# Graph network kernel: another order of VectorE's work in the two message stages

## The chip, the cores and the metric

The kernel runs on one core of one Trainium2 chip. The metric is the device time of one execution in microseconds (us), the median over several runs. Lower is better. The core has five engines with queues of their own: TensorE (PE; its weight loads are shown apart as PEld), VectorE (DVE), ScalarE (ACT), GpSimd (POOL) and SyncE (SP). They are tied together by semaphores only.

## The reference

Four graph layers are applied one after the other to 12,500 nodes with 16 features and 400,000 edges, each followed by a residual and a layer norm. The edges are sorted by their target. The two layers that the change is about compute one message per edge and sum the messages at the edge's source:

```
# layer 1: message = silu(x[dst] (x) attr . W), summed by src
m = einsum('ei,ej,ijh->eh', x[col], edge_attr_8, W_msg_tp) * norm   # 16 x 8 products per edge
m = silu(m);  agg = segment_sum(m @ W_lin, row)
# layer 2: a two-sided "sheaf" layer: reflections of both ends of an edge
# layer 3: message = (attr @ kernel + bias) . x[dst], summed by src
transformed = einsum('eij,ej->ei', (edge_attr_16 @ kernel + bias).reshape(-1, 16, 16), x[dst])
aggregated  = segment_sum(transformed, src)
```

The kernel moves the multiplication by W_lin behind the sum.

## The kernel before

**Tiling.** The edges lie on 128 partitions. A chunk is 25 columns of edges (CW), so 3200 edges, and there are 125 chunks (NCH). `messages(...)` runs once for layer 1 ("first message stage", `finish1`) and once for layer 3 ("second message stage", `finish3`). `sheaf(...)` is the stage between them. Names that begin with msg_ are the tiles of either message stage.

**One chunk of a message stage.** VectorE spreads the node's row over its edges with 16 scans (`spread_own`, L1567, into the PSUM tile `own_ps`; 32 scans in the second message stage) and forms the outer products of a half chunk in one instruction (`multiply`, L1581, 13 and 12 columns; the halves are `parts`). TensorE takes the 25 columns in eight groups: it transposes a group (L1605, `msg_fps`), ScalarE copies it out (L1659, `msg_flip`), and TensorE multiplies it by the weights (L1616, `msg_mps`). After four groups a half chunk stands in PSUM (semaphore `multiplied`). VectorE then makes the messages of the half: in the first stage silu as product / (1 + exp(-product)). It scales the product (L2187, semaphore `asked`), ScalarE takes the exponential (L1663 for the first half, L1666 for the second, semaphore `said`), and VectorE adds one, takes the reciprocal (L2190) and multiplies (L2191). In the second stage it is one addition (L2313). The semaphore `done` counts finished halves.

**Two ways to sum by source.** The first `cp` columns of a chunk are scattered to their places in DRAM by GpSimd, one indirect DMA per column (L1533): 19 columns in the first message stage, 21 in the second (11 in the sheaf stage). They are summed later by a scan. GpSimd starts a half when `done` allows it. The remaining `cd` columns (6, 4 and 14) are summed by TensorE (`DirectSums`): VectorE turns the source into a quotient and a remainder by 8 and makes one compare mask per column (`hot_q`, L1410), a mask of eight (`hot8`, L1399, in SBUF), splits the message into three bf16 pieces, and multiplies the pieces with `hot8` (`left`, L1405). TensorE multiplies `left` by `hot_q` (L1427, 12 matmuls per column) two chunks later, in between the groups of that chunk.

**What sets the order.** Each engine's instructions are written out in order. On VectorE `both(now, before)` weaves two chunks: it spreads and multiplies chunk i+1 (now) and finishes chunk i (before). On ScalarE the first half's exponential stands behind the copy of group 5 of the same chunk, and the second half's behind the copy of group 1 of the next chunk. As a queue runs in order, what stands behind a waiting instruction waits too:

```
if exponential and g == 5:
    act.wait_ge(asked, 2 * i + 1)
    act.activation(work[0][:, :, :], work[0][:, :, :], ACT.Exp).then_inc(said, 1)
```

Message tiles are double: `post` waits before it writes a chunk's messages until the scatters of the chunk two before have landed (`scattered`). `sheaf` uses the same `DirectSums.vector`.

Of the kernel before, what the change touches and what calls it, by code (L numbers as in the profile page):

```python
# [5 lines left out]
P = 128  # L6
CW = 25
# [12 lines left out]
TOP_EXP = 85.0  # L20
# [111 lines left out]
def gnn_kernel(nc, x, src, dst, edge_attr_16, edge_attr_8, node_vec1,  # L132
# [74 lines left out]
    with root:  # L207
# [1142 lines left out]
        class DirectSums:  # L1350
# [4 lines left out]
            def __init__(self, name, cp, ctx):  # L1355
# [10 lines left out]
                self.hot8 = sb(f"{name}_dhot8", [P, CD, 8], BF16, ctx)  # L1366
# [6 lines left out]
                self.steps, self.keyed, self.hot, self.used, self.zero_set, self.let_in = (  # L1373
                    sem(f"{name}_d{n}") for n in ("steps", "keyed", "hot", "used", "zero_set", "let_in"))
# [11 lines left out]
            def vector(self, dve, i, b, turn, first, msg):  # L1386
                ch = self.chain
                ch.begin(i)
                if not (first and b < self.depth):
                    dve.wait_ge(self.used, self.cd * (i + 1 - self.depth))  # L1390
                left, hot_q = self.left[:, b], self.hot_q[:, b]
# [5 lines left out]
                ch.add(dve.tensor_copy(self.pieces[:, 0, :, :], msg[:, self.cp:CW, :]))  # L1397
                ch.link(dve.tensor_copy(self.k8[:, :], self.part[:, 1, :]))
                ch.add(dve.tensor_tensor(self.hot8[:, :, :], iota_8[:, :].unsqueeze(1).to_broadcast([P, self.cd, 8]),  # L1399
                                         self.k8[:, :].unsqueeze(2).to_broadcast([P, self.cd, 8]), ALU.is_equal))  # L1400
                ch.link(dve.tensor_tensor(self.rest[:, :, :], msg[:, self.cp:CW, :], self.pieces[:, 0, :, :], ALU.subtract))
                ch.link(dve.tensor_copy(self.pieces[:, 1, :, :], self.rest[:, :, :]))
                ch.link(dve.tensor_tensor(self.pieces[:, 2, :, :], self.rest[:, :, :], self.pieces[:, 1, :, :], ALU.subtract))
                for s_ in range(3):
                    last = dve.tensor_tensor(left[:, s_, :, :].rearrange("p t (k f) -> p t k f", f=D),  # L1405
                                             self.pieces[:, s_, :, :].unsqueeze(2).to_broadcast([P, self.cd, 8, D]),
                                             self.hot8[:, :, :].unsqueeze(3).to_broadcast([P, self.cd, 8, D]), ALU.mult)
                    ch.add(last)
                for t in range(self.cd):
                    dve.tensor_scalar(hot_q[:, t, :], iota_q[:, :], self.q[:, t:t + 1], None, ALU.is_equal  # L1410
                                      ).then_inc(self.hot, 1)

            def tensor_start(self, pe):
                pe.wait_ge(self.zero_set, 1)
                for n in range(4):
                    pe.matmul(self.acc[:, n, :], self.zero[:, 0:P], self.zero[:, :], start=True, stop=False,
                              skip_group_check=True)

# [50 lines left out]
        def messages(name, attr, fills, outer_of, weights, finish, cp, exponential=False):  # L1469
# [4 lines left out]
            lots = len(weights)  # L1474
            attr_v, ex_v = edges(attr), edges(ex32)
# [4 lines left out]
            with ExitStack() as ctx:  # L1480
# [10 lines left out]
                sums = DirectSums(name, cp, ctx)  # L1491
# [48 lines left out]
                def _(dve):  # L1540
# [5 lines left out]
                    def post(i, b, turn, first, h):  # L1546
# [5 lines left out]
                        dve.wait_ge(multiplied, G * i + 4 * h + 4)  # L1552
                        finish(dve, ch, 2 * i + h, msg[b][:, lo:hi, :],
                               msg_ps[h][:, 0:(hi - lo) * D].rearrange("p (t f) -> p t f", f=D), work[h],
                               bias[b][:, lo:hi, :] if bias else None, asked, said).then_inc(done, 1)
                        dve.wait_ge(done, 2 * i + h + 1)
# [808 lines left out]
```

## Time and profile before

| | us |
|---|---|
| median of 3 runs | 24690.48 |
| lowest and highest run | 24659.93 and 24719.64 |
| span of the profiled execution | 24659.6 |
| first message stage, first to last scatter | 9379.88 to 12917.80 |
| VectorE busy over the span | 16508.2 (67%) |
| GpSimd busy over the span | 17282.8 (70%) |
| TensorE busy over the span | 16181.2 (66%) |

The profiled execution has no other time than its span, which is 0.3 us under the shortest run; so nearly nothing lies around it. "Busy" is the sum of the durations of an engine's instructions. "Idle before" is put down to a releaser, the engine and line whose semaphore came last, or to "issue", where the profile shows nothing that was waited for. PEclk is the granted TensorE clock as a share of full speed.

### The profile page before, as it was taken

Reading aid. Unit: us, or ns where it says so; the run is one execution under the profiler, and the core shown is the slowest. Engines: PE = TensorE matmul, PEld = TensorE weight load, DVE = VectorE, ACT = ScalarE, POOL = GpSimd, SP = SyncE. Lnnn points to the kernel's source line nnn. Section 1 sums busy time; section 2 is a strip of 40 time slices with the busy share of each in tenths; the row PEclk is TensorE's granted clock in tenths of the full one; section 3 lists DMA queues with packets and bytes.
Section 4 is the critical chain, followed back from the end, with each engine's and each line's share of the span. In section 5 each row is a group of like instructions: output and inputs, shape, how many; then the busy total and the mean of one; then the engine's idle time right before and its main releaser. Section 6 shows DMA issues by size and latency. Waiting matters only on the chain. (4 is left out here: it accounts for less than half of the span.)

```text
span 24659.6 us, 360590 instructions
## 1 busy us (share of the span) xinstructions
PE 16181.2 (66%) x101303; PEld 11996.9 (49%) x101306; DVE 16508.2 (67%) x41461; ACT 4085.6 (17%) x8782; POOL 17282.8 (70%) x17318
## 2 busy tenths in 40 slices
PE   4211110366666636888874599999999946999993
PEld 3201110265555524555553355555555525777773
DVE  7679986288887825666663477777777754666664
ACT  0000000122222211111111111111111101222221
POOL 5777777577777756666662777777777765777774
PEclk8555555555555557888885799999999976999996
DMA  3211111011111101111111111111111120111112
GB/s 100 92 32 44 44 39 33 16 32 32 31 32 32 31 13 24 24 24 24 23 29 63 20 20 20 20 20 20 20 19 20 20 79 19 27 27 27 28 28 81
DMA packets 987740, 818.50 MB, mean 33 GB/s; under 512 B 576094, under 2 KB 891774, under 8 KB 978176
## 3 DMA queue, kind: packets, MB, share of 16 engines
q0 software_dynamic: 553728, 188.15, 6.1%
q1 hardware_dynamic: 340872, 293.56, 4.3%
q10 hardware_dynamic: 93024, 335.59, 3.5%
q14 instruction: 87, 0.71, 0.0%
q8 instruction: 29, 0.48, 0.0%
HBM read 418.06 MB, written 397.89 MB: 33 GB/s over the span
## 5 line engine op out<-in xcount | busy, mean ns | idle before, releaser
L1533 POOL DMA_INDIRECT msgs<-msg_msg,msg_pos x5000 | 4986.9, 997 | 2242.3 <-issue 1447.6
L1785 POOL DMA_INDIRECT sheaf_got<-table,sheaf_idx x3125 | 3299.2, 1056 | 952.7 <-issue 952.7
L1427 PE MATMUL sheaf_dps<-sheaf_dhotq,sheaf_dleft 128*128 x21000 | 3827.6, 340 | 0.0
L994 POOL DMA_INDIRECT gat_got<-table,gat_idx x3125 | 2963.1, 948 | 954.2 <-issue 952.1
L1427 PE MATMUL msg_dps<-msg_dhotq,msg_dleft 128*128 x15000 | 3002.9, 359 | 0.0
L1427 PEld LDWEIGHTS sheaf_dps<-sheaf_dhotq,sheaf_dleft 128*128 x21000 | 2107.9, 101 | 1501.7 <-issue 244.1
L1005 POOL DMA_INDIRECT ring<-table,src_all x2325 | 2216.6, 953 | 732.4 <-issue 708.0
L1336 PE MATMUL place_look_ps<-place_nexts,place_hot_at 98*128 98x128 f32 x5250 | 1716.5, 465 | 1160.8 <-DVE place_same L1241 976.1
L1605 PE MATMUL msg_fps<-ident,msg_outer 128*128 128x128 f32 x9375 | 1704.6, 296 | 953.3 <-ACT msg_flip L1659 919.2
L1659 ACT COPY msg_flip<-msg_fps 128x384 f32<-128x384 f32 (+1 forms) x3000 | 1473.0, 491 | 5020.6 <-PE msg_fps L1605 5015.2
L1427 PEld LDWEIGHTS msg_dps<-msg_dhotq,msg_dleft 128*128 x15000 | 1605.2, 111 | 1126.0 <-issue 376.5
L356 PE MATMUL hist_s_counts<-hist_s_hot_k,hist_s_hot_a 128*98 128x128 bf16 x3125 | 362.9, 314 | 2576.4 <-DVE hist_s_hot_k L309 2576.4
L1336 PEld LDWEIGHTS place_look_ps<-place_nexts,place_hot_at 98*128 98x128 f32 x5250 | 1355.9, 317 | 1428.2 <-DVE place_same L1241 1070.2
L1793 POOL DMA_INDIRECT msgs<-sheaf_msg,sheaf_pos x1375 | 1540.7, 1120 | 451.1 <-issue 451.1
L1072 DVE TENSOR_TENSOR_SCAN gat_acc<-gat_ex_out,gat_acc,gat_px 128x25 f32<-128x25 f32 x10000 | 1681.7, 245 | 8.8
L1605 PEld LDWEIGHTS msg_fps<-ident,msg_outer 128*128 128x128 f32 x9375 | 1118.9, 151 | 1152.9 <-ACT msg_flip L1659 1065.8
L1616 PEld LDWEIGHTS msg_mps<-w_edge,msg_flip 128*128 128x128 f32 x12500 | 1652.3, 202 | 9.3 <-issue 1.5
L1616 PE MATMUL msg_mps<-w_edge,msg_flip 128*128 128x16 f32 x12500 | 1617.5, 258 | 0.0
L356 PEld LDWEIGHTS hist_s_counts<-hist_s_hot_k,hist_s_hot_a 128*98 128x98 bf16 x3125 | 336.6, 203 | 2603.3 <-DVE hist_s_hot_k L309 2603.3
L1581 DVE TENSOR_TENSOR msg_outer<-msg_att,msg_ops 128x3328 f32<-128x3328 f32 x250 | 871.0, 3484 | 957.3 <-PE msg_fps L1605 957.0
L1919 ACT COPY sheaf_cat_t<-sheaf_cps 32x384 f32<-32x384 f32 x1000 | 480.8, 481 | 3729.9 <-PE sheaf_cps L1879 3719.9
L1410 DVE TENSOR_SCALAR sheaf_dhotq<-iota_q,sheaf_dq 128x1568 bf16<-128x1568 int16 x1750 | 1097.1, 700 | 0.0
(466 smaller groups left out, 29167.9 us busy)
## 6 DMA issues: line engine op xcount, KB each, us to landing
msg_ex<-ex SPq DMA_DIRECT2D x250, 400.0 KB
gat_sums<-gat_acc ACTq DMA_DIRECT2D x125, 675.0 KB, 3.1
msgs<-msg_msg,msg_pos POOLq DMA_INDIRECT x5000
tail_m<-msgs SPq DMA_DIRECT2D x21, 3000.0 KB
src_sums<-tail_acc ACTq DMA_DIRECT2D x21, 3000.0 KB, 16.6
gat_sums<-gat_acc ACTq DMA_DIRECT2D x125, 425.0 KB, 2.5
ring<-table,src_all POOLq DMA_INDIRECT x3125
ex<-zeros ACTq DMA_DIRECT2D x25, 2000.0 KB
```

Source lines behind the costliest of these rows:

```text
L994: pool.indirect_dma_start(got[b][:, j, :], None, table, bass.IndirectOffsetOnAxis(idx[b][:, j:j + 1], 0)).then_inc(gathered[b], 16)
L1005: pool.indirect_dma_start(ring[:, i % AHEAD, j, :], None, table, bass.IndirectOffsetOnAxis(src_all[:, c:c + 1], 0)).then_inc(gathered[i % ...
L1072: dve.tensor_tensor_scan(acc[b][:, :, c], ex_out[:, 0, h, :], px[:, h, f, :], acc[1 - b][:, CW - 1, c:c + 1], ALU.mult, ALU.add)
L1336: pe.matmul(self.look_ps[q][:, n * NK:(n + 1) * NK], self.hot_at[g][:, n, :], self.nexts[q][:, n, :], start=True, stop=False, skip_group_c ...
L1410: dve.tensor_scalar(hot_q[:, t, :], iota_q[:, :], self.q[:, t:t + 1], None, ALU.is_equal).then_inc(self.hot, 1)
L1427: last = pe.matmul(self.acc[:, n, 0:self.BQ], left, hot_q, start=False, stop=False, skip_group_check=True)
L1533: pool.indirect_dma_start(msgs, bass.IndirectOffsetOnAxis(pos[b][:, j:j + 1], 0), msg[b][:, j, :], None).then_inc(scattered[b], 16)
L1605: last = pe.transpose(flip_ps[:, k * P:(k + 1) * P], outer[g // 4][:, t - parts[g // 4][0], n * P:(n + 1) * P], ident[:, :])
L1616: last = pe.matmul(msg_ps[h][:, c * D:(c + 1) * D], flip[q][n][:, k * P:(k + 1) * P], weights[n], start=(n == 0), stop=(n == lots - 1), sk ...
L1659: act.copy(flip[q][n][:, 0:len(ts) * P], flip_ps[:, 0:len(ts) * P]).then_inc(copied, 1)
L1785: pool.indirect_dma_start(got[b][:, j, :], None, table3, bass.IndirectOffsetOnAxis(idx[b][:, j:j + 1], 0)).then_inc(gathered[b], 16)
L1793: pool.indirect_dma_start(msgs_2, bass.IndirectOffsetOnAxis(pos[b][:, j:j + 1], 0), msg[b][:, j, :], None).then_inc(scattered[b], 16)
```

## The change

The work of VectorE in a message stage is put into another order, and one tile moves from SBUF to PSUM. `finish` is split into `ask` (the scaled product for the exponential) and the rest. `DirectSums.vector` is split into `keys` (quotient, remainder, `hot8`, the compare masks) and `shares` (the pieces and `left`). The weave becomes: ask for the first half's exponential, spread and multiply the next chunk's first half, finish the first half, ask for the second half's, keys, finish the second half, multiply the next chunk's second half, shares. `hot8` lies behind `own` in the PSUM tile `own_ps`, as f32 rather than bf16, in the two message stages; in the sheaf stage it stays in SBUF, and there `keys` and `shares` follow each other. A new semaphore `lefted` counts finished `left` tiles; TensorE waits for it at the start of a chunk, and VectorE before it writes `hot8` and the messages again.

```
-            def vector(self, dve, i, b, turn, first, msg):
+            def keys(self, dve, i, b, turn, first):
...
+                if not (first and b == 0):
+                    dve.wait_ge(self.lefted, i)
...
                 ch.add(dve.tensor_copy(self.q[:, :], self.part[:, 0, :]))
-                ch.add(dve.tensor_copy(self.pieces[:, 0, :, :], msg[:, self.cp:CW, :]))
                 ch.link(dve.tensor_copy(self.k8[:, :], self.part[:, 1, :]))
-                ch.add(dve.tensor_tensor(self.hot8[:, :, :], iota_8[:, :].unsqueeze(1).to_broadcast([P, self.cd, 8]),
+                ch.add(dve.tensor_tensor(self.hot8, iota_8[:, :].unsqueeze(1).to_broadcast([P, self.cd, 8]),
                                          self.k8[:, :].unsqueeze(2).to_broadcast([P, self.cd, 8]), ALU.is_equal))
+                for t in range(self.cd):
+                    dve.tensor_scalar(hot_q[:, t, :], iota_q[:, :], self.q[:, t:t + 1], None, ALU.is_equal
+                                      ).then_inc(self.hot, 1)
+
+            def shares(self, dve, i, b, msg):
+                ch = self.chain
+                left = self.left[:, b]
+                ch.link(dve.tensor_copy(self.pieces[:, 0, :, :], msg[:, self.cp:CW, :]))
                 ch.link(dve.tensor_tensor(self.rest[:, :, :], msg[:, self.cp:CW, :], self.pieces[:, 0, :, :], ALU.subtract))
...
-                for t in range(self.cd):
-                    dve.tensor_scalar(hot_q[:, t, :], iota_q[:, :], self.q[:, t:t + 1], None, ALU.is_equal
-                                      ).then_inc(self.hot, 1)
+                last.then_inc(self.lefted, 1)
...
+                hot8 = own_ps[:, CW * D:CW * D + (CW - cp) * 8].rearrange("p (t k) -> p t k", k=8)
+                sums = DirectSums(name, cp, ctx, hot8)
...
+                    def ask_half(i, b, turn, first, h):
+                        dve.wait_ge(multiplied, G * i + 4 * h + 4)
+                        if not (first and b == 0):
+                            dve.wait_ge(done, 2 * i + h - 1)
+                        ask(dve, prod_of(h), work[h], asked)
+
+                    def finish_half(i, b, turn, first, h):
...
                             if not first:
                                 dve.wait_ge(scattered[b], 16 * cp * turn)
+                                dve.wait_ge(sums.lefted, i - 1)
+                        if exponential:
+                            dve.wait_ge(said, 2 * i + h + 1)
+                        else:
+                            dve.wait_ge(multiplied, G * i + 4 * h + 4)
...
                     def both(now, before):
+                        if before and exponential:
+                            ask_half(*before, 0)
                         if now:
                             spread_own(*now)
-                        for h in range(2):
-                            if now:
-                                multiply(*now, h)
-                            if before:
-                                post(*before, h)
+                            multiply(*now, 0)
                         if before:
-                            sums.vector(dve, *before, msg[before[1]])
+                            finish_half(*before, 0)
+                            if exponential:
+                                ask_half(*before, 1)
+                            sums.keys(dve, *before)
+                            finish_half(*before, 1)
+                        if now:
+                            multiply(*now, 1)
+                        if before:
+                            dve.wait_ge(done, 2 * before[0] + 2)
+                            sums.shares(dve, before[0], before[1], msg[before[1]])
...
                     def body(i, r, first):
+                        if not isinstance(i, int) or i > 1:
+                            sums.tensor_ready(pe, i - 2)
                         pe.wait_ge(outered, 2 * i + 1)
...
-                        sums.vector(dve, i, b, turn, first, msg[b])
+                        sums.keys(dve, i, b, turn, first)
+                        sums.shares(dve, i, b, msg[b])
```

VectorE's queue in the first message stage, kernel before, from the spreading of a chunk (msg_ops is `own_ps`) to the first of the steps behind the second half's messages; 208 elements are the first half, 192 the second:

```order
L1567 SCALAR_TENSOR_TENSOR msg_ops<-keep_d,msg_carry,msg_ex 128x25 x16
L1570 COPY msg_carry<-msg_ops 128x16
L1581 TENSOR_TENSOR msg_outer<-msg_ops,msg_att 128x1664
L2187 TENSOR_SCALAR msg_work<-msg_mps 128x208
L2189 TENSOR_SCALAR msg_work<-msg_work 128x208
L2190 RECIPROCAL msg_work<-msg_work 128x208
L2191 SCALAR_TENSOR_TENSOR msg_msg<-msg_mps,msg_work 128x208
L1581 TENSOR_TENSOR msg_outer<-msg_ops,msg_att 128x1536
L2187 TENSOR_SCALAR msg_work<-msg_mps 128x192
L2189 TENSOR_SCALAR msg_work<-msg_work 128x192
```

The same engine and stage in the changed kernel, from the first half's request (L2225, which was L2187) to the second half's:

```order
L2225 TENSOR_SCALAR msg_work<-msg_mps 128x208
L1592 SCALAR_TENSOR_TENSOR msg_ops<-keep_d,msg_carry,msg_ex 128x25 x16
L1595 COPY msg_carry<-msg_ops 128x16
L1606 TENSOR_TENSOR msg_outer<-msg_ops,msg_att 128x1664
L2228 TENSOR_SCALAR msg_work<-msg_work 128x208
L2229 RECIPROCAL msg_work<-msg_work 128x208
L2230 SCALAR_TENSOR_TENSOR msg_msg<-msg_mps,msg_work 128x208
L2225 TENSOR_SCALAR msg_work<-msg_mps 128x192
```

The request of either half stood directly ahead of the instruction that needs its exponential (L2189); now the scans and the outer product stand between them for the first half.

VectorE's queue in the first message stage, changed kernel, the rows that follow (the keys, the second half's messages, the next outer product, and the first step of the shares):

```order
L1396 TENSOR_SCALAR msg_dpart<-msg_dkey 128x6
L1397 TENSOR_SCALAR msg_dpart<-msg_dkey 128x6
L1399 CAST msg_dq<-msg_dpart 128x6
L1400 CAST msg_dk<-msg_dpart 128x6
L1401 TENSOR_TENSOR msg_ops<-iota,msg_dk 128x48
L1404 TENSOR_SCALAR msg_dhotq<-iota_q,msg_dq 128x1568 x6
L2228 TENSOR_SCALAR msg_work<-msg_work 128x192
L2229 RECIPROCAL msg_work<-msg_work 128x192
L2230 SCALAR_TENSOR_TENSOR msg_msg<-msg_mps,msg_work 128x192
L1606 TENSOR_TENSOR msg_outer<-msg_ops,msg_att 128x1536
L1411 CAST msg_dpieces<-msg_msg 128x96
```

The six compare masks (before L1410, last in the chunk) now stand ahead of the second half's messages, and the second outer product behind them; L1401 writes into msg_ops, the PSUM tile.

## Rows read from the trace of the kernel before

**Rows 1.** Busy time by stage: window, length, busy us (instructions), clock, DMA share, GB/s.

```profile
9800.00:12800.00 3000.00, 2437.04 (x15528) 1773.05 (x15526) 2025.02 (x4742) 471.27 (x1056) 2027.71 (x2004) 0.86 0.10 24
...
21000.00:24200.00 3200.00, 2945.22 (x21988) 2457.93 (x21988) 2149.92 (x5989) 873.23 (x1776) 2294.00 (x2331) 0.94 0.11 28
```

**Rows 2.** Timeline, one turn, first message stage: start, us, engine, line, [idle before].

```profile
11014.63 0.36 DVE L2187 TENSOR_SCALAR msg_work<-msg_mps 128x208 f32<-128x208 f32 x1
11015.02 0.38 ACT L1663 ACTIVATE msg_work<-msg_work 128x208 f32<-128x208 f32 x1 [7.01 <-DVE msg_work L2187]
...
11015.91 0.88 PE L1605 MATMUL msg_fps<-ident,msg_outer 128*128 128x128 f32 x3 [4.93 <-ACT msg_flip L1659]
...
11024.26 0.52 PE L1605 MATMUL msg_fps<-ident,msg_outer 128*128 128x128 f32 x3
...
11027.51 0.37 ACT L1666 ACTIVATE msg_work<-msg_work 128x192 f32<-128x192 f32 x1
...
11027.91 0.43 DVE L2189 TENSOR_SCALAR msg_work<-msg_work 128x192 f32<-128x192 f32 x1 [3.10 <-ACT msg_work L1666]
...
11030.00 4.14 PE L1427 MATMUL msg_dps<-msg_dhotq,msg_dleft 128*128 x24
...
11038.38 0.74 PE L1616 MATMUL msg_mps<-w_msg,msg_flip 128*128 128x16 f32 x6
```

**Rows 3.** Waits, 9800 to 12800: who <- whom, us in total, times, longest.

```profile
PE msg_fps L1605 <- ACT msg_flip L1659: 545.2, 105, 5.7
DVE msg_work L2187 <- PE msg_mps L1616: 542.4, 106, 6.0
...
POOL msgs L1533 <- DVE msg_msg L2191: 402.7, 135, 4.4
DVE msg_work L2189 <- ACT msg_work L1666: 329.3, 106, 3.1
```

**Rows 4.** Groups on GpSimd in the sheaf stage, 14100 to 19800.

```profile
L1785 POOL DMA_INDIRECT sheaf_got<-table,sheaf_idx x2863 | 3024.8, 1057 | 872.5 <-issue 872.5
L1793 POOL DMA_INDIRECT msgs<-sheaf_msg,sheaf_pos x1265 | 1418.0, 1121 | 385.5 <-issue 385.5
```

**Rows 5.** Groups of instructions, 9800 to 12800: count | busy us, mean ns | idle.

```profile
L1405 DVE TENSOR_TENSOR msg_dleft<-msg_dpieces,msg_dhot 128x768 bf16<-128x768 bf16 x318 | 285.7, 952 | 3.7
L1581 DVE TENSOR_TENSOR msg_outer<-msg_ops,msg_att 128x1664 f32<-128x1664 f32 x105 | 198.6, 1892 | 0.0
```

**Rows 6.** One line, L1533: duration ns min/median/max, first and last start.

```profile
L1533 POOL DMA_INDIRECT msgs<-msg_msg,msg_pos x5000: 963/969/1725, 9379.9 to 24285.8; - x193
```

**Rows 7.** Timeline of one turn: three scatters and the VectorE line beside them.

```profile
11032.18 2.70 DVE L1405 TENSOR_TENSOR msg_dleft<-msg_dpieces,msg_dhot 128x768 bf16<-128x768 bf16 x3
11032.41 1.57 POOL L1533 DMA_INDIRECT msgs<-msg_msg,msg_pos  x1 [0.30 <-issue]
...
11034.29 1.44 POOL L1533 DMA_INDIRECT msgs<-msg_msg,msg_pos  x1 [0.30 <-issue]
...
11039.85 1.07 POOL L1533 DMA_INDIRECT msgs<-msg_msg,msg_pos  x1 [0.31 <-issue]
```

**Rows 8.** Timeline of GpSimd: first and last scatter of the first message stage.

```profile
9379.88 0.99 POOL L1533 DMA_INDIRECT msgs<-msg_msg,msg_pos  x1 [23.47 <-DVE msg_msg L2191]
...
12916.83 0.97 POOL L1533 DMA_INDIRECT msgs<-msg_msg,msg_pos  x1 [0.30 <-issue]
```

**Rows 9.** GpSimd's scatters and the clock in two windows of the second message stage.

```profile
21250.00:21450.00 200.00, 146.49 (x149) 0.97 0.11 28
...
21850.00:22050.00 200.00, 138.81 (x141) 0.91 0.11 28
```

**Rows 10.** Busy time and clock in short windows of both message stages.

```profile
11044.00:11050.00 6.00, 5.38 (x23) 3.62 (x24) 3.85 (x4) 0.96 (x3) 2.27 (x3) 0.58 0.17 29
20650.00:20850.00 200.00, 189.29 (x1135) 161.06 (x1135) 116.68 (x325) 47.88 (x98) 124.27 (x126) 0.73 0.10 24
```

**Rows 11.** Timeline of TensorE right behind its wait, a turn later.

```profile
11045.29 1.30 PE L1616 MATMUL msg_mps<-w_msg,msg_flip 128*128 128x16 f32 x6
```

More of the change, by code:

```diff
@@ L1372, in __init__ @@
                 self.key_in = [sem(f"{name}_dkey_in{b}") for b in range(2)]
-                self.steps, self.keyed, self.hot, self.used, self.zero_set, self.let_in = (
-                    sem(f"{name}_d{n}") for n in ("steps", "keyed", "hot", "used", "zero_set", "let_in"))
+                self.steps, self.keyed, self.hot, self.lefted, self.used, self.zero_set, self.let_in = (
+                    sem(f"{name}_d{n}") for n in ("steps", "keyed", "hot", "lefted", "used", "zero_set", "let_in"))
             def load(self, sp, i, b, first):
@@ L1466, in both_sums, with messages @@
             ch.link(dve.tensor_tensor(seg[:, :, :], seg[:, :, :], settled["sums"][:, :, :], ALU.add))
-        def messages(name, attr, fills, outer_of, weights, finish, cp, exponential=False):
+        def messages(name, attr, fills, outer_of, weights, ask, finish, cp):
             de = attr.shape[1]
             lots = len(weights)
+            exponential = ask is not None
             attr_v, ex_v = edges(attr), edges(ex32)
@@ L1551, in post @@
                                 dve.wait_ge(scattered[b], 16 * cp * turn)
[L1552 to L1556, printed above, removed]
+                                dve.wait_ge(sums.lefted, i - 1)
[3 more added lines that the diff above has]
+                            dve.wait_ge(multiplied, G * i + 4 * h + 4)
+                        finish(dve, ch, msg[b][:, lo:hi, :], prod_of(h), work[h],
+                               bias[b][:, lo:hi, :] if bias else None).then_inc(done, 1)
                     def spread_own(i, b, turn, first):
@@ L1646, in _ @@
                     for i in (NCH - 2, NCH - 1):
+                        sums.tensor_ready(pe, i)
                         sums.tensor(pe, i, i % 2, 0, sums.cd)
@@ L1883, in body @@
                     def body(i, r, first):
+                        if not isinstance(i, int) or i > 1:
+                            sums.tensor_ready(pe, i - 2)
                         turn_group(i, 0, first)
@@ L1904, in _ @@
                     for i in (NCH - 2, NCH - 1):
+                        sums.tensor_ready(pe, i)
                         sums.tensor(pe, i, i % 2, 0, sums.cd)
@@ L2183, in outer_nodes_edges, with ask1, finish1 @@
                 return mine, att
-            def finish1(dve, ch, i, msg, prod, work, own, asked, said):
+            def ask1(dve, prod, work, asked):
                 dve.tensor_scalar(work[:, :, :], prod, -norm_msg, TOP_EXP, ALU.mult, ALU.min).then_inc(asked, 1)
-                dve.wait_ge(said, i + 1)
+            def finish1(dve, ch, msg, prod, work, own):
                 ch.link(dve.tensor_scalar(work[:, :, :], work[:, :, :], 1.0, None, ALU.add))
@@ L2310, in outer_edges_nodes, with finish3 @@
                 return att, mine
-            def finish3(dve, ch, i, msg, prod, work, own, asked, said):
+            def finish3(dve, ch, msg, prod, work, own):
                 return dve.tensor_tensor(msg[:, :, :], prod, own, ALU.add)
-            messages("msg3", edge_attr_16, 2 * D, outer_edges_nodes, [w[:, :] for w in w_edge], finish3, CP_3)
+            messages("msg3", edge_attr_16, 2 * D, outer_edges_nodes, [w[:, :] for w in w_edge], None, finish3, CP_3)
             renew_semaphores()
```

18 lines of the change are left out of this document (10 added, 8 removed).

## The prediction

> **What bounds the kernel now.** I read the busy time by stage first, then the waits, then one turn of the timeline. In the first message stage no engine is full: of 3000 us VectorE is busy 2025, TensorE 2437, GpSimd 2028 [rows 1]. A loop of waits sets the pace. GpSimd issued 2004 scatters there, 19 per chunk, so 105.5 chunks passed and a turn takes 3000 / 105.5 = 28.44 us.
>
> The loop stands in the timeline [rows 2]. VectorE asks for the first half's exponential at 11014.63, behind the sums, the scans and the outer product. ScalarE has waited 7.01 us for it, and as its queue runs in order, the copy of group 6 waits too; so TensorE stands still for 4.93 us. Only then can it finish the second half. VectorE waits for that at L2187 (542.4 us in 106 waits), asks for the second exponential, waits for it as well (329.3 us), because it stands behind the copy of the next chunk's group 1, and then does the sums alone [rows 3]. Each engine waits in turn for the next.
>
> How short could a turn be, engine by engine?
> - VectorE: 28.44 less its two large waits, (542.4 + 329.3) / 105.5 = 8.26, is 20.2 us [rows 1, 3].
> - TensorE: from the transposes at 11024.26 to the product that ends at 11038.38 + 0.74 is 14.86 us; left are group 7's transposes (0.52), two products (0.74 each) and 24 matmuls (4.14), together 6.14. So 21.0 us at full clock [rows 2].
> - GpSimd: a scatter takes 2027.71 / 2004 = 1.012 us in the mean [rows 1] and 0.305 us to the next one (1258.0 / 4128 in the sheaf stage, where it never waits for another engine [rows 4]). 19 times 1.317 is 25.0 us. The missing 3.4 us are its waits for VectorE, of which 402.7 us are listed [rows 3].
>
> So with the loop opened, GpSimd is the next bound.
>
> **The change part by part.** *First exponential asked for early.* The request now stands ahead of the scans and the outer product. ScalarE has it before it copies group 5 out or soon after, TensorE keeps going, and the finish finds the exponential ready. The 4.93 us of TensorE go. *Second exponential and the keys.* Between its request and its use now stand the keys with six compare masks; ScalarE needs TensorE's first two groups of the next chunk for it, whose outer product is already there. The 3.1 us of VectorE go. What is late next is the second outer product, now behind keys and finish. TensorE has its own first half to do meanwhile. Counting half of each engine's turn, 10.1 stand against 10.5 us, so no wait; were VectorE's stretch a third longer (13.5), the turn would be 24.0 us, still below GpSimd's.
>
> *Nothing added on VectorE.* Every instruction stays, with the same count. Its 20.2 us contain all of them; below GpSimd's pace it has 4 us to spare. That spare also covers the keys' load: it is started by the landing of the scatters two chunks back, as before, but its use moves ahead by about half a turn, so it may be waited for by a part of a DMA's time. If this cover were gone, the whole wait would count, 125 times.
>
> *New waits.* TensorE waits for `lefted` of chunk i-2 ahead of chunk i, with the whole chunk queued behind. Those shares end in VectorE's turn for chunk i-1's spreading, before the outer product that TensorE waits for anyway: nothing. VectorE's own `lefted` waits look at work that it finished earlier in its queue: nothing.
>
> *Mask of eight in PSUM.* L1405 reads it. With both inputs in SBUF it takes 952 ns for 768 elements; the outer product, with one input in PSUM, takes 1892 ns for 1664 [rows 5]. That is 1.24 and 1.14 ns an element, so the price lies between -0.08 and, if the PSUM instruction's fixed part were all extra, +0.1 us for each of three instructions; I take nothing, since VectorE has the spare. The Trainium skill (VectorE: DVE Perf Modes, "The perf-mode tier table") speaks against the move: a two-tensor operation in bf16 runs at twice the base rate from SBUF and only at the base rate with any PSUM operand. By that L1405 would double, at most 2.9 us on VectorE, a turn of 23.1 us there. The trace does not agree: 952 ns for 768 elements is no faster per element than the PSUM row.
>
> What the move can give lies on GpSimd. The median scatter takes 969 ns [rows 6], the mean 1012. In the turn shown, those that run beside L1405 take 1.57 and 1.44 us, another one 1.07 [rows 7]. So the excess of 19 x 0.043 = 0.82 us a turn sits mostly beside L1405. If it goes, a turn is 19 x (0.969 + 0.305) + 0.10 = 24.3 us. If it stays, 25.0. I take 24.3: the outer products, long VectorE instructions with one input in PSUM, have ordinary scatters beside them. The Trainium skill says why it should go (SBUF — State Buffer, "Who interferes with whom"): a VectorE instruction with two SBUF inputs contends with a GpSimd instruction that reads SBUF, one with a single SBUF input does not. By it the turn is 24.3, without it 25.0.
>
> *Sum, first message stage.* From first to last scatter it takes 9379.88 to 12917.80, 3537.9 us [rows 8]. 125 turns of 24.3 are 3039, a gain of 499. I take off 9 us, twice TensorE's wait of 4.9, for the first two turns, before the engines run ahead: 490.
>
> *Second message stage.* No exponential is asked for. 2331 scatters are 111 turns of 28.8 us; GpSimd's own share is 21 x (0.984 + 0.305) = 27.1, TensorE is busy 92% [rows 1]. The messages wait for TensorE's products, which nothing here makes earlier. Where the clock is 0.97 of full, 149 scatters pass in 200 us, at 0.91 only 141 [rows 9], so TensorE sets the pace. VectorE is busy 19.4 of 28.8 us and takes the moved steps in its pauses. Value nothing; ends: -220 us if GpSimd's 1.8 us a turn went, and +21 us if two more of the 200 us windows fell to 0.91.
>
> *Sheaf stage.* GpSimd runs without a pause: 3024.8 + 1418.0 + 1258.0 = 5700.8 of 5700 us [rows 4]. Only the order within the sums changes, with the mask still in SBUF. Its calls stand 443 us above 4128 medians; a tenth of that either way is 44 us. Value nothing.
>
> Own time: the span, 24659.6, less 490 is 24,170. The median of the runs lies 30.9 above the span, so I predict 24,200.
>
> **The rivals.**
> - *The excess stays (B).* Then 125 x 25.0 = 3128, the gain is 410 - 9 = 401: 24,289. For it: 1.07 beside another line; against: the rows beside L1405.
> - *TensorE sets the pace (C).* Its clock falls with the wait and is still 0.58 for 6 us after it [rows 10]; a product of six matmuls takes 1.30 us there [rows 11] against 0.74, a factor 1.76. At today's 0.86 in the mean (28% of the time at half) a turn would take 21.0 / 0.879 = 23.9, below 24.3. At 0.80 it takes 25.4: 3175 us, gain 354, so 24,336. Against: the wait that lets the clock fall goes.
> - *The loop stays closed (D).* Another link, such as the second outer product or the keys' load, takes the place of the waits in full: 24,690. Against: it would have to add 7 us to TensorE's 21.0.
> - *Slower (E).* A TensorE that is busy without pause is not granted the full clock: in the first 200 us of the second message stage it is busy 95% of the time at a clock of 0.73 [rows 10]. By the same factor a turn breaks even with 28.44 at a clock of 0.70; at 0.60 it takes 32.1 us, 125 x 3.7 = 460 more: 25,150. Against: the sustained 0.94 later in that stage [rows 1].
>
> **How the numbers follow.** The forecast (A) has 0.68, B 0.14, C 0.10, D 0.04, E 0.04. A, B and C are faster by over 0.2% (49 us, about what a measurement can tell), so faster 0.92, the same 0.04, slower 0.04. The range: A alone with every scatter at 969 ns and no start loss is 24,178, less 44 from the sheaf stage and a little from the second message stage: 24,110. Upwards it takes in B and C with the same 44 and 21 us: 24,420.
>
> **What would show it.** In the first message stage: GpSimd listed with no wait but "issue", 24.3 us a turn, some 12420 to 12430 as the end of its last scatter if the stage starts at 9380; mean scatter below 0.98 us. VectorE waiting at the first half's finish, for the scatters' landing, and no longer for L1663 or L1666; TensorE's wait for ScalarE below 1 us at a time. The second message stage at 28 to 29 us a turn and the sheaf stage, 36 calls a turn, at 49.7 us (5700 x 36 / 4128). I am wrong if GpSimd still waits for VectorE in each turn, or if the clock there falls below 0.8.

## The result

| | before | changed |
|---|---|---|
| median, us (4 runs each) | 24676.3 | 24089.24 |
| lowest and highest run | 24659.93, 24719.64 | 24073.29, 24094.29 |
| ratio | | 0.9753 [0.9734, 0.9772] |
| span of the profiled execution | 24659.6 | 24071.5 |

The change is 587 us faster. 24,200 was predicted with 24,110 as the low end, so the sign and the mechanism of the first message stage came as forecast, and the time fell 21 us below the range. Executions in a slower state, some 6% longer at a lower TensorE clock, are left out of the medians and ratios; the profile of e3 is of one, so only its first message stage is read. Where the 588.1 us between the two spans came from, by the first and last instruction of each stretch in the two profiles (a plus is a gain):

| stretch | before, us | changed, us | gain |
|---|---|---|---|
| start to first scatter of the first message stage | 9379.9 | 9386.4 | -6.5 |
| first message stage, to the first load of its tail | 3553.2 | 3057.3 | +495.9 |
| tail, to the first gather of the sheaf stage | 818.7 | 819.2 | -0.5 |
| sheaf stage, first gather to last scatter | 6242.1 | 6212.0 | +30.1 |
| to the first product of the second message stage | 641.4 | 653.4 | -12.0 |
| second message stage, first to last product | 3634.8 | 3553.7 | +81.1 |
| from there to the end | 389.5 | 389.5 | 0 |

Up to the end of the first message stage 489.4 us were gained, where 490 were forecast. The other 98.7 us come from later stretches, for which nothing was forecast: 81.1 from the second message stage and, with the 12.0 lost behind it, 18.1 from the sheaf stage.

### The profile page after: what moved, and what is told of

The parts are those of the page before. It is cut to its first block and busy times, and to the rows that moved or that the text cites. A ratio compares the mean times of both kernels' runs of the same rounds, so it can differ in the third digit from the quotient of the medians.

```text
span 24071.5 us, 361200 instructions
## 1 busy us (share of the span) xinstructions
PE 15948.4 (66%) x101306; PEld 11824.1 (49%) x101306; DVE 16446.5 (68%) x41461; ACT 4107.4 (17%) x8782; POOL 17145.2 (71%) x17318
## 5 line engine op out<-in xcount | busy, mean ns | idle before, releaser
L1546 POOL DMA_INDIRECT msgs<-msg_msg,msg_pos x5000 | 4878.9, 976 | 1776.8 <-issue 1504.8
L1438 PE MATMUL msg_dps<-msg_dhotq,msg_dleft 128*128 x15000 | 2879.6, 348 | 2.1 <-DVE msg_dleft L1416 2.1
L1005 POOL DMA_INDIRECT ring<-table,src_all x2325 | 2217.5, 954 | 733.1 <-issue 707.6
L1694 ACT COPY msg_flip<-msg_fps 128x384 f32<-128x384 f32 (+1 forms) x3000 | 1474.8, 492 | 5043.7 <-PE msg_fps L1637 5042.3
L1637 PE MATMUL msg_fps<-ident,msg_outer 128*128 128x128 f32 x9375 | 1666.6, 291 | 393.7 <-ACT msg_flip L1694 287.1
L1648 PEld LDWEIGHTS msg_mps<-w_edge,msg_flip 128*128 128x128 f32 x12500 | 1620.3, 199 | 8.5 <-issue 0.2
L1648 PE MATMUL msg_mps<-w_edge,msg_flip 128*128 128x16 f32 x12500 | 1589.6, 256 | 0.0
L1637 PEld LDWEIGHTS msg_fps<-ident,msg_outer 128*128 128x128 f32 x9375 | 1101.2, 149 | 601.2 <-ACT msg_flip L1694 424.9
L386 POOL DMA_INDIRECT ring<-table,src_all x800 | 755.0, 944 | 432.8 <-issue 272.2
```

Source lines behind the costliest of these rows:

```text
L1005: pool.indirect_dma_start(ring[:, i % AHEAD, j, :], None, table, bass.IndirectOffsetOnAxis(src_all[:, c:c + 1], 0)).then_inc(gathered[i % ...
L1438: last = pe.matmul(self.acc[:, n, 0:self.BQ], left, hot_q, start=False, stop=False, skip_group_check=True)
L1546: pool.indirect_dma_start(msgs, bass.IndirectOffsetOnAxis(pos[b][:, j:j + 1], 0), msg[b][:, j, :], None).then_inc(scattered[b], 16)
L1637: last = pe.transpose(flip_ps[:, k * P:(k + 1) * P], outer[g // 4][:, t - parts[g // 4][0], n * P:(n + 1) * P], ident[:, :])
L1648: last = pe.matmul(msg_ps[h][:, c * D:(c + 1) * D], flip[q][n][:, k * P:(k + 1) * P], weights[n], start=(n == 0), stop=(n == lots - 1), sk ...
L1694: act.copy(flip[q][n][:, 0:len(ts) * P], flip_ps[:, 0:len(ts) * P]).then_inc(copied, 1)
```

## The profile after

Lines moved: the scatter L1533 is now L1546, the request L2187 is L2225, L2189 to L2191 are L2228 to L2230, `multiply` L1581 is L1606, the transposes L1605 are L1637, the products L1616 are L1648, ScalarE's copy L1659 is L1694, its exponentials are L1698 and L1701, `left` L1405 is L1416, L2313 is L2352.

Busy time of the changed kernel in the first and second message stage (length; PE, PEld, DVE, ACT, POOL busy us with counts; clock; DMA share; GB/s), against [rows 1]:

```profile
9800.00:12300.00 2500.00, 2292.25 (x15083) 1659.26 (x15082) 1953.24 (x4626) 476.65 (x1027) 1904.94 (x1952) 0.92 0.12 28
...
20230.00:23580.00 3350.00, 3074.07 (x23403) 2577.22 (x23402) 2251.74 (x6390) 930.09 (x1892) 2419.14 (x2481) 0.96 0.11 28
```

1952 scatters are 102.7 turns of 19, so a turn takes 24.33 us (before 28.44, forecast 24.3). A scatter takes 1904.94 / 1952 = 0.976 us in the mean (before 1.012). The clock rose from 0.86 to 0.92. The second message stage went from 28.8 to 3350 / (2481 / 21) = 28.36 us a turn.

Waits of the changed kernel, 9800 to 12300 (us in total, times, longest), against [rows 3]:

```profile
POOL msgs L1546 <- issue: 589.3, 1933, 0.3
DVE msg_work L2228 <- DMA msgs<-msg_msg,msg_pos: 489.9, 103, 5.2
...
PE msg_mps L1648 <- DVE msg_msg L2230: 130.2, 91, 2.5
...
PE msg_fps L1637 <- DVE msg_outer L1606: 61.2, 48, 1.6
PEld msg_fps L1637 <- ACT msg_flip L1694: 28.9, 191, 0.2
...
POOL msgs L1546 <- DVE msg_msg L2230: 5.8, 19, 0.3
```

The four waits of the old loop are all but gone. GpSimd's time between two scatters is its own 0.305 us; its waits for VectorE add up to 5.8 us, where they had been 402.7. VectorE waits 4.8 us a turn for the landing of scatters: the wait points back at GpSimd, as it should where GpSimd sets the pace. TensorE had waited 5.2 us at a time for ScalarE before its transposes; of this only the 0.15 us at a time of its weight loads are left. Two small waits of TensorE for VectorE are new, and neither reaches GpSimd.

One turn of the changed kernel (start, us, engine, line, what it does, idle before), against [rows 2] and [rows 7]:

```profile
11005.88 2.68 DVE L1416 TENSOR_TENSOR msg_dleft<-msg_dpieces,msg_ops 128x768 bf16<-128x768 bf16 x3
...
11006.27 0.97 POOL L1546 DMA_INDIRECT msgs<-msg_msg,msg_pos  x1 [0.30 <-issue]
...
11007.54 0.96 POOL L1546 DMA_INDIRECT msgs<-msg_msg,msg_pos  x1 [0.31 <-issue]
...
11008.49 0.36 DVE L2225 TENSOR_SCALAR msg_work<-msg_mps 128x208 f32<-128x208 f32 x1
...
11008.77 3.00 DVE L1592 TENSOR_TENSOR_SCAN msg_ops<-keep_d,msg_carry,msg_ex 128x25 f32<-128x25 f32 x16
...
11008.88 0.38 ACT L1698 ACTIVATE msg_work<-msg_work 128x208 f32<-128x208 f32 x1 [1.68 <-DVE msg_work L2225]
...
11011.92 1.89 DVE L1606 TENSOR_TENSOR msg_outer<-msg_ops,msg_att 128x1664 f32<-128x1664 f32 x1
...
11018.76 0.27 DVE L2228 TENSOR_SCALAR msg_work<-msg_work 128x208 f32<-128x208 f32 x1 [4.96 <-DMA msgs<-msg_msg,msg_pos]
```

The request (11008.49) now stands ahead of the scans and the outer product; the exponential is ready 9.5 us before L2228 uses it, and ScalarE had waited 1.68 us where it had waited 7.01. The two scatters beside L1416 take 0.97 and 0.96 us, where 1.57 and 1.44 stood beside L1405.

The price of the mask in PSUM, from the groups of the same stretch (count, busy us, mean ns, idle), against [rows 5]:

```profile
L1416 DVE TENSOR_TENSOR msg_dleft<-msg_dpieces,msg_ops 128x768 bf16<-128x768 bf16 x309 | 276.3, 949 | 3.6
```

949 ns against 952: nothing.

First and last scatter of the stage, against [rows 8]:

```profile
9386.45 1.00 POOL L1546 DMA_INDIRECT msgs<-msg_msg,msg_pos  x1 [25.96 <-DVE msg_msg L2230]
...
12427.38 0.96 POOL L1546 DMA_INDIRECT msgs<-msg_msg,msg_pos  x1 [0.30 <-issue]
```

12428.34 - 9386.45 = 3041.9 us, against 3537.9: 496 less.

## The experiments

My theory: the gain is that of the first message stage alone, made of the early request (the loop opens) and of the mask in PSUM (the scatters run undisturbed); the rest of the 588 us belongs to single executions and not to the change. The main rival: the new order also serves the second message stage, some 80 us. In the stage lengths below (us, one profiled execution each), the stages are bounded as in the table above. All kernels but the one before have the new counter `lefted`.

| kernel | ratio, 95% interval | first message stage | sheaf stage | second message stage |
|---|---|---|---|---|
| before (profile) | 1 | 3553 | 6242 | 3635 |
| changed | 0.9753 [0.9734, 0.9772] | 3057 | 6212 | 3554 |
| e1, change in the first stage only | 0.9778 [0.9744, 0.9813] | 3055 | 6218 | 3650 |
| e2, change in the second stage only | 0.9983 [0.9965, 1.0001] | 3557 | 6218 | 3569 |
| e3, mask in SBUF | 0.9828 [0.9794, 0.9861] | 3166 | | |
| e4, mask only | 0.9979 [0.9962, 0.9995] | 3564 | 6215 | 3623 |
| e5, request only | 0.9822 [0.9799, 0.9844] | 3145 | 6217 | 3582 |
| e6, request put back | 0.9903 [0.9877, 0.9929] | 3332 | 6207 | 3653 |
| e9, changed kernel again | 0.9803 [0.9781, 0.9825] | 3054 | 6204 | 3614 |
| e12, request and mask | 0.9791 [0.9773, 0.9810] | 3051 | 6215 | 3569 |
| e10, changed, TensorE filled | 0.9780 [0.9767, 0.9794] | 3055 | 6206 | 3615 |
| e11, e1, TensorE filled | 0.9780 [0.9767, 0.9793] | 3057 | 6215 | 3569 |
| e8, changed, 18 scatters | 0.9722 [0.9704, 0.9740] | 2898 | 6207 | 3590 |

### e1_first_only and e2_third_only: one message stage at a time

e1 uses the new order and the PSUM mask in the first message stage and the old order with the mask in SBUF elsewhere, e2 the same in the second stage:

```
-    run_turns_woven(dve, NCH, both)
+    run_turns_woven(dve, NCH, both_old if name in ('msg3',) else both)     # e2: ('msg1',)
-    sums = DirectSums(name, cp, ctx, hot8)
+    sums = DirectSums(name, cp, ctx, None if name in ('msg3',) else hot8)  # e2: ('msg1',)
```

> The change in the first message stage alone; the second message stage and the sheaf stage keep the order and the SBUF mask of the kernel before. If the whole 490 us of the first message stage stand alone and the other two stages owe what they gained to the change in them: 24,676 - 490 = about 24,186, first message stage from first to last scatter about 3045 us, second message stage about 3635 us, sheaf stage about 6240 us. If the second message stage's gain of about 70 us is only TensorE's clock falling less often in that execution, whatever the order: its length lies anywhere between 3555 and 3635 us, and the median near 24,090 to 24,190.

> The change in the second message stage alone; the first message stage and the sheaf stage as before. If the new order or the mask there is worth 70 us: about 24,605, second message stage about 3560 us with at most two windows of 200 us at a clock of 0.91 or less. If not: 24,676 within 30 us, and six or seven such windows. First message stage 3538 us with either.

e1 has the gain within its interval: a median of 24159.53 us, and its fastest run, 24068.77, is as fast as the changed kernel's (24073.29). e2 is worth 0.17% with an interval that ends at 1.0001. The profiles pull the other way, 3650 us in the old order of e1, more than either guess had, and 3569 in the new one of e2. Two single executions did not settle what the second stage gains.

### e3_mask_sbuf and e4_mask_only: the mask of eight

e3 is the changed kernel with the mask in SBUF; e4 is the old order with the mask in PSUM.

```
-    sums = DirectSums(name, cp, ctx, hot8)
+    sums = DirectSums(name, cp, ctx, None)        # e3: the mask in SBUF again
```

> The changed kernel with the mask of eight back in SBUF as bf16 in both message stages; its order is kept. If the two-input VectorE instruction holds GpSimd up: mean scatter back at about 1.01 us in the first message stage, a turn of 25.0 us, 125 x 0.7 = 88 us more than the changed kernel, about 24,175. If the order alone makes the gain and GpSimd's calls do not care: 24,090. In the second message stage TensorE sets the pace, so no more than 10 us there by either.

> The kernel before with nothing but the mask of eight in PSUM in the two message stages (and the counter that TensorE waits for). As the loop of waits sets the pace in the first message stage, GpSimd's calls get shorter (mean 0.975 us) and its waits longer: no gain there, within 15 us. If the second message stage's gain comes from the mask: 70 us less, 24,605; if not, 24,676.

e3's windows (columns as above) and one turn of its timeline:

```profile
9800.00:12300.00 2500.00, 2268.86 (x14576) 1635.32 (x14573) 1883.76 (x4463) 461.17 (x991) 1925.59 (x1885) 0.90 0.12 27
```

```profile
11012.18 0.97 POOL L1546 DMA_INDIRECT msgs<-msg_msg,msg_pos  x1 [0.30 <-issue]
...
11013.09 2.70 DVE L1416 TENSOR_TENSOR msg_dleft<-msg_dpieces,msg_dhot 128x768 bf16<-128x768 bf16 x3
...
11013.46 1.43 POOL L1546 DMA_INDIRECT msgs<-msg_msg,msg_pos  x1 [0.31 <-issue]
...
11015.19 1.43 POOL L1546 DMA_INDIRECT msgs<-msg_msg,msg_pos  x1 [0.30 <-issue]
```

The two scatters beside L1416 are at 1.43 us again, and only its second input has changed: msg_dhot, bf16 in SBUF, where it was f32 in msg_ops. The mean rises to 1.0215 us. 19 x 125 x (1.0215 - 0.976) = 108 us, and the stage is 109 us longer (3166). So rival B's cost is real, and the mask's move removes it. The runs agree: 24231.9 us in the median, where about 24,175 had been expected, 72 more than e1 in the same series. So does a second pair, e5 and e12 below, whose one difference is the mask: 3145 and 3051 us, 94 less with the mask in PSUM.

e4's windows, and its waits in the same stretch:

```profile
9800.00:12800.00 3000.00, 2432.00 (x15441) 1767.04 (x15440) 2020.32 (x4725) 468.52 (x1050) 1948.35 (x1997) 0.86 0.10 24
```

```profile
DVE msg_work L2270 <- PE msg_mps L1694: 542.1, 105, 6.0
POOL msgs L1576 <- DVE msg_msg L2275: 482.2, 128, 5.2
```

In the old order the scatters are just as short (1948.35 / 1997 = 0.976 us), but the stage does not get shorter (3564 against 3553): the loop's wait is the same 542 us, and GpSimd waits 482.2 us for VectorE where it had waited 402.7 [rows 3]. What it saves on the scatters it waits longer. The mask is worth 94 to 109 us behind an open loop and nothing behind a closed one; the 0.2% of the ratio, 0.9979, is less than the 0.5% between the two comparisons of the changed kernel (e9 below).

### e5_ask_only, e6_late_ask and e12_ask_mask: the early request

e5 is the old kernel with the first half's request moved ahead of the scans (its old place is empty), e12 the same with the mask in PSUM, e6 the changed kernel with the request directly ahead of its use:

```
 def both_old(now, before):
+    if before and exponential:
+        ask_half(*before, 0)           # e5, e12
     if now:
         spread_own(*now)
```

```
 def both(now, before):
-    if before and exponential:
-        ask_half(*before, 0)
     if now:
         spread_own(*now)
         multiply(*now, 0)
     if before:
+        if exponential:
+            ask_half(*before, 0)       # e6
         finish_half(*before, 0)
```

> The kernel before with one step moved: in the first message stage the first half's exponential is asked for ahead of the scans; masks in SBUF, sums where they were. If the request alone opens the loop: TensorE's wait of 4.9 us goes, GpSimd sets the pace at 25.0 us a turn, 3.4 x 125 = 425 us faster than before, about 24,230. If the second request and the keys are needed as well, the wait of 3.1 us on VectorE stays and a turn ends between 25.0 and 28.4: 24,400 or more.

> The changed kernel with the first half's request put back directly ahead of its use; all the rest stays. If the request is what opens the loop: ScalarE waits again behind group 5, TensorE for it by 4 to 5 us a turn, and a turn takes about 25.8 us: 190 us more than the changed kernel, about 24,280. If moving the keys and the second outer product made the gain: 24,090 as the changed kernel.

> The kernel before with two parts of the change: the first half's early request and the mask of eight in PSUM; the keys, the second half's finish and the outer products stay in the old order. If GpSimd is all that paces the first message stage once the request is early: that stage takes 3057 us as in the changed kernel, and the total is the changed kernel's within its spread, 24,080 to 24,200. If the moved keys are needed to reach GpSimd's pace without its hold-ups: 3100 us or more.

Windows of e5, and its waits:

```profile
9800.00:12300.00 2500.00, 2249.03 (x14662) 1612.24 (x14660) 1928.60 (x4493) 450.42 (x998) 1921.92 (x1897) 0.91 0.12 27
```

```profile
POOL msgs L1576 <- issue: 578.4, 1897, 0.3
DVE msg_work L2273 <- DMA msgs<-msg_msg,msg_pos: 467.4, 100, 4.9
```

The request alone opens the loop: GpSimd waits only for itself, at 25.04 us a turn (19 per turn) with the scatters still at 1.013. That is the turn for which rival B was priced, 25.0. The stage is 408 us shorter than before, and the kernel takes 24173.96 us.

Windows of e6, and its waits:

```profile
9800.00:12300.00 2500.00, 2163.55 (x13795) 1564.16 (x13794) 1780.17 (x4229) 418.93 (x939) 1747.03 (x1783) 0.89 0.11 26
```

```profile
DVE msg_work L2225 <- PE msg_mps L1648: 647.1, 94, 7.3
...
PE msg_fps L1637 <- ACT msg_flip L1694: 320.8, 94, 3.6
POOL msgs L1546 <- DVE msg_msg L2230: 238.1, 93, 2.8
```

Without the early request the loop is back in a milder form: TensorE waits 3.4 us a turn for ScalarE, VectorE 6.9 for TensorE, and GpSimd 2.5 for VectorE; a turn takes 26.64 us and the stage 275 us more, where I had worked out 190. So what e6 keeps won 1.8 us a turn against the 28.44 of the old loop. I put it down to the keys, the second request and the second outer product, as the mask was worth nothing in e4's closed loop; no run takes them one by one.

e12's windows:

```profile
9800.00:12300.00 2500.00, 2269.21 (x15114) 1655.04 (x15113) 1981.59 (x4623) 463.64 (x1027) 1903.79 (x1956) 0.92 0.12 28
```

1956 scatters of 0.973 us, four more than the changed kernel had, and 24103.37 us. In the first message stage request and mask together are the whole change (3051 us against 3057); the second request's new place, the early keys and the later outer product add nothing once the request is early.

### e9_changed_again: the changed kernel in another series of runs

No edit.

> The changed kernel as it is, beside more runs of the kernel before. If its gain over the forecast 490 us belongs to the order in the second message stage: its fast runs lie within 24,070 to 24,100 again, 70 us below the kernel with the change in the first stage alone. If it is TensorE's clock falling by chance: they spread over 24,070 to 24,180 like those of that kernel, and the second message stage of this execution has another length than 3554 us.

24136.89 us against 24628.0, ratio 0.9803 [0.9781, 0.9825]; the first comparison's interval ended at 0.9772. The two intervals do not overlap, so a comparison of this kernel carries more than its own interval shows. The runs spread from 24083.55 to 24219.72, as expected if the clock falls by chance. The first message stage is the same to 3 us (3054); the second takes 60 us more (3614). Two of its 100 us windows (columns as in the first fence of the profile after):

```profile
21030.00:21130.00 100.00, 91.59 (x702) 76.85 (x701) 66.39 (x180) 27.95 (x57) 72.66 (x76) 0.97 0.11 28
21130.00:21230.00 100.00, 93.52 (x626) 76.28 (x626) 61.70 (x187) 24.81 (x50) 64.84 (x67) 0.85 0.10 27
```

At 0.85, a mean between TensorE's two levels of 1.2 and 2.4 GHz, 67 scatters pass where 76 pass at 0.97. Of the 34 windows from 20230 on, e9 has six below 0.90 and the changed kernel's profile one; five windows with some 9 of 75 scatters missing are 5 x 12 = 60 us, the difference found. The kernel before has such windows too; two of them, and the one of the changed kernel:

```profile
20800.00:20900.00 100.00, 93.92 (x621) 77.47 (x621) 62.53 (x181) 25.04 (x51) 65.34 (x67) 0.83 0.10 24
20900.00:21000.00 100.00, 93.84 (x616) 77.34 (x616) 62.53 (x184) 24.77 (x50) 65.54 (x67) 0.82 0.09 24
```

```profile
21030.00:21130.00 100.00, 93.34 (x644) 77.21 (x644) 61.91 (x170) 25.47 (x52) 68.23 (x70) 0.87 0.10 25
```

The mean clock of the stage's first 3500 us goes with its length in all twelve profiles (e3 left out), whatever the order:

| mean clock | old order | new order |
|---|---|---|
| 0.95 | 3569 (e12), 3569 (e11) | 3554 (changed), 3569 (e2) |
| 0.94 | 3582 (e5) | 3590 (e8), 3615 (e10) |
| 0.93 | 3623 (e4), 3635 (before) | 3614 (e9) |
| 0.92 | 3650 (e1) | 3653 (e6) |

At the same mean clock the stage is about as long in either order, and each order has profiles at every level.

### e10_full and e11_full_old: TensorE without its short waits

Both add products of a zero tile to the direct sums (the result stays as it is) where TensorE waits for ScalarE's copy in the second message stage, about nine a turn; e10 in the new order, e11 in e1's old order.

```
+    def fill(k):
+        if name in ('msg3',):
+            for _ in range(k):
+                pe.matmul(sums.acc[:, 0, 0:sums.BQ], sums.zero[:, 0:P], sums.zero[:, 0:sums.BQ],
+                          start=False, stop=False, skip_group_check=True)
...
+    if n:
+        fill(1 if g else 0)
...
+    if g == 0:
+        fill(2)
```

> The changed kernel with about nine more matmuls a turn in the second message stage (zero times zero, added to the sums), put where TensorE waits 0.2 to 0.7 us for ScalarE's copies. If what spreads the runs is TensorE's clock falling in the sparse spots of that stage: the clock stays above 0.97, the stage takes about 125 x 27.5 = 3440 us and the total about 24,000, with a spread below 40 us. If the clock falls for another reason, or the matmuls delay the copies: 3555 to 3700 us and a spread of 100 us as before.

> The kernel with the change in the first message stage alone, with the same more matmuls in the second message stage in its old order. If the order there is worth nothing and only the clock differs: the second message stage as long as in the other kernel with these matmuls, within 15 us, and the total too. If the order is worth 70 us by itself: 70 us longer.

Windows of e1, and the same windows of e11, which differs from it only by the zero products:

```profile
20630.00:20730.00 100.00, 91.81 (x698) 76.34 (x697) 65.10 (x177) 27.11 (x56) 73.51 (x75) 0.97 0.12 31
20730.00:20830.00 100.00, 93.72 (x620) 77.09 (x619) 62.50 (x180) 25.12 (x52) 65.24 (x67) 0.83 0.10 24
20830.00:20930.00 100.00, 93.85 (x616) 77.30 (x616) 62.38 (x186) 24.77 (x51) 65.59 (x67) 0.82 0.10 24
```

```profile
20630.00:20730.00 100.00, 96.54 (x744) 77.70 (x743) 65.56 (x171) 27.89 (x57) 73.63 (x76) 0.98 0.11 26
20730.00:20830.00 100.00, 96.61 (x706) 77.56 (x704) 72.25 (x209) 27.16 (x55) 73.07 (x75) 0.93 0.11 30
20830.00:20930.00 100.00, 96.76 (x737) 78.52 (x735) 62.47 (x165) 27.42 (x56) 71.34 (x72) 0.97 0.10 25
```

With the fill no window falls below 0.90 in either order (e1 had seven), but many stand at 0.93 instead of 0.97. The second message stage takes 3615 and 3569 us, not the 3440 that I had worked out for a steady clock. What the runs do say: with the same zero products, 24096.67 us in the new order and 24094.34 in the old one, spread over only 50 and 61 us. Together with the table by clock, this shows no worth of the order of VectorE's work in the second message stage.

### e8_cp18: one scatter less per turn

If GpSimd paces the first message stage, moving one of its 19 columns to TensorE must pay 0.976 + 0.305 = 1.28 us a turn, 160 us.

```
-CP_1, CP_2, CP_3 = 19, 11, 21
+CP_1, CP_2, CP_3 = 18, 11, 21
```

> The changed kernel with 18 instead of 19 columns scattered in the first message stage and 7 instead of 6 summed by TensorE. GpSimd's turn falls from 24.35 to 18 x 1.28 = 23.1 us; TensorE's rises from 21.0 to 23.1 at full clock. If GpSimd paces alone: up to 156 us faster, 23,950 to 24,000. If TensorE, whose clock is 0.92 there, takes over: 23.1 / 0.92 = 25.1 us a turn, 95 us slower than the changed kernel.

Its windows, and its waits in that stretch:

```profile
9800.00:12200.00 2400.00, 2334.54 (x16584) 1708.94 (x16583) 2076.47 (x4796) 477.53 (x1043) 1829.16 (x1873) 1.00 0.13 29
```

```profile
POOL msgs L1546 <- issue: 570.8, 1872, 0.3
DVE msg_work L2228 <- DMA msgs<-msg_msg,msg_pos: 260.4, 99, 2.8
```

The stage takes 2898 us, 159 less, at 23.06 us a turn, and the kernel 23958.37 us, faster than both kernels (ratio 0.9722 to the old one, with an interval below e10's and e11's of the same series). GpSimd still waits for no other engine (0.3 us in all), but TensorE is now busy 97% of the time at full clock, 22.4 of the 23.06 us a turn, so I estimate that a further column has little left to win; that was not run.

## Why the prediction was right, and where it failed

- *What bounds the first message stage; the request.* Right. The request alone takes 408 us out of the stage (e5), its return costs 275 (e6).
- *GpSimd as the next bound at 24.3 us.* Right: 24.33, and one scatter less is worth one scatter, 1.27 of the 1.28 us (e8). The sum had 0.10 us beside 19 x (0.969 + 0.305) that no row gives; 0.12 were measured. Rivals C and E did not come: the clock rose to 0.92, and in e8 a TensorE busy 97% of the time had 1.00.
- *Mask in PSUM: no price on VectorE, 0.82 us a turn on GpSimd.* Right: 949 ns for 952, so L1405 did not double, and 94 to 109 us for the 89 that lie between A and B.
- *Second exponential and the keys.* Their waits went, but they were not needed for it (e12).
- *New waits and the keys' load.* The `lefted` waits do not show. TensorE's wait for L2230, 1.4 us at a time, had not been named; it costs nothing while GpSimd paces.
- *Sum of the first message stage, 490 us.* 496 from first to last scatter, since most of the 9 us for the start were not lost; 6.5 went again in a later first scatter, for which the sum had nothing. That the two cancel, to 489.4, is luck.
- *Sheaf stage, value nothing, 44 either way.* It was 30.1 us shorter, inside the bound, and 12.0 were lost again before the next stage's first product. From its first gather to that product, before takes 6883.5 us and the other eleven profiles 6857 to 6865, in either order of the sums; so the order is worth nothing here too. Whether the profile of before was one long execution, or the counter `lefted`, the one edit of the change that is in this stage in all eleven, shortens it by some 20 us, no run tells: there is one profile of before, its gathers are longer through the whole stage at the same clock (1056 ns in the mean, 1042 to 1046 in the others), and e2 and e4 ran at 0.9983 and 0.9979.
- ***Second message stage, value nothing, ends -220 and +21.*** This step failed: the term stood at nothing and measured 81.1 us. The value was right for the change (the table by clock, and e10 against e11), but the stage's 3634.8 us were taken as the kernel's, and they were one execution's. The profiles spread from 3554 to 3653 us whatever the order, by the time that TensorE spends at a lower clock: before's mean was 0.93, with windows of 0.82 to 0.84, the changed one's 0.95, with a single one of 0.87, and that is the 81 us. The views that would have shown it were there, 0.73 at the start of the stage and 0.97 and 0.91 later [rows 9, 10]; I used them for who sets the pace and for a loss of 21 us, not for what a profile without the low windows would be. Then I let the range's low end take only "a little" from this stage.
- *The basis.* The median was to lie 30.9 us above the span, as before; it lies 17.7 above. The 98 us that the spans gained beyond 490 and these 13 are the 111 us between 24,200 and 24,089. So the first series had a long execution as its basis and short ones as its result: in e9's series the same kernel took 24136.89 us, inside the range, at a ratio of 0.9803, and 24,200 to the 24,690 that the forecast started from is 0.9801.

Still open: what decides how many low windows an execution gets. With TensorE's pauses filled they became a milder, steadier loss (0.93), and the time was that of the same mean clock without the fill. Open as well: whether the mask in PSUM would pay in the sheaf stage, where GpSimd sets the pace; that (e7) was not measured.

## What to carry to other kernels

Where every engine of a stage is idle a little, follow one turn around the loop and move the earliest request, not the most work: one instruction moved ahead of 5 us of other work was worth 408 us here, and a cheaper scatter nothing until then (e4). When the loop is open, price the next bound per instruction (duration plus gap to the next one); it is then also the price of every such instruction that can be moved elsewhere. And before a profile's stage is taken as the kernel's time, look at how its clock varies from window to window: what an undisturbed stretch would give belongs in the range, on the fast side too.

## What the runs showed of the hardware that was not expected

- The VectorE product of the pieces and the mask lengthens a scatter that starts beside it when both its inputs lie in SBUF, 1.43 us, and not when the mask lies in PSUM, 0.97 (e3; the mask's type changes with its place). The Trainium skill (SBUF — State Buffer, "Who interferes with whom") names this contention, between a VectorE instruction with two SBUF inputs and a GpSimd instruction that reads SBUF, and the trace agrees. The hold-up was 0.46 us for each of two scatters beside three operations of 0.9 us in a row.
- Zero products in TensorE's short waits raised its busy share from 92 to 94% of a window to 97% and took its low-clock windows away (e1's 0.82 to 0.84 became 0.93 to 0.97 in e11), without shortening the stage below what other executions have (3569 and 3615 us against 3554 to 3653).
- One kernel's second message stage varies by some 60 us from execution to execution with TensorE's mean clock (the changed kernel twice: 3554 us at 0.95, 3614 at 0.93).
